# Attention and expert layers in one kernel: high-part products ahead of low-part products in its last stage, and the score factors one slot later

**Profiler page.** The page is one execution under the profiler, slowest core; times in us unless marked ns, Lnnn a source line. Parts: engine busy times, 40 slices in busy tenths (PEclk is TensorE's granted clock), DMA queues, the critical chain, the costliest instruction groups (busy, mean ns, idle before and its releaser), DMA issues.

```text
span 1334.5 us, 26642 instructions
## 1 busy us (share of the span) xinstructions
PE 1315.5 (99%) x10389; PEld 1160.0 (87%) x10389; DVE 764.8 (57%) x2317; ACT 737.5 (55%) x2092; POOL 67.7 (5%) x112
## 2 busy tenths in 40 slices
PE   8999999999999999999999999999999999999988
PEld 8889889988998789988899888998899888998877
DVE  6744556646565555655566465564656654564585
ACT  4366656556465564655555664555655556466522
POOL 0000000000000000010000100001000000001010
PEclk9999999999999999999999999999999999999999
DMA  8321531132123221224112141213212212122100
GB/s 298 122 80 64 143 127 64 64 97 96 48 64 96 80 96 48 70 75 127 64 39 89 64 127 49 68 60 112 96 48 64 80 52 98 59 64 79 49 1 32
DMA packets 51452, 108.47 MB, mean 81 GB/s; under 512 B 8225, under 2 KB 32001, under 8 KB 50689
## 3 DMA queue, kind: packets, MB, share of 16 engines
q1 hardware_dynamic: 51328, 106.77, 24.7%
HBM read 89.98 MB, written 16.78 MB: 80 GB/s over the span
## 4 chain that ended last, share of the span: by engine, by line
PE 93%; DVE 4%; ACT 1%; issue 1%; DMA 0%; SPq 0%; DVEq 0%; ACTq 0%
PE bank L114 64%; PE bank L1053 8%; PE bank L1063 5%; PE bank L1022 3%; PE bank L1163 3%; PE bank L1175 2%; PE bank L1042 2%; PE bank L991 2%; PE bank L1012 1%; PE bank L1117 1%; PE bank L1205 1%; ACT logit L755 1%; PE bank L1029 0%; DMA raw<-in_L_xattn_q_w_dram 0%; PE bank L983 0%
## 5 line engine op out<-in xcount | busy, mean ns | idle before, releaser
L755 ACT ACTIVATE logit<-logit,least 128x64 f32<-128x64 f32 x512 | 171.0, 337 | 180.5 <-DVE least L1562 180.5
L114 PE MATMUL bank<-sv,ct_hi 128*128 128x256 f32 x1024 | 195.8, 290 | 0.0
L114 PE MATMUL bank<-so,ao_hi 128*128 128x256 f32 x1008 | 194.0, 291 | 0.1
L114 PEld LDWEIGHTS bank<-sv,ct_hi 128*128 128x128 f32 x1024 | 158.2, 188 | 13.0 <-issue 10.7
L114 PEld LDWEIGHTS bank<-so,ao_hi 128*128 128x128 f32 x1008 | 153.3, 188 | 7.7 <-issue 7.6
L1053 PEld LDWEIGHTS bank<-pt,v_sb 128*128 128x128 f32 x1024 | 133.2, 191 | 17.3 <-issue 6.8
L773 ACT ACTIVATE v_sb<-bank 128x512 f32<-128x512 f32 x128 | 76.3, 596 | 127.2 <-PE bank L114 127.2
L114 PE MATMUL bank<-sv,ct_lo 128*128 128x256 f32 x512 | 142.9, 279 | 0.0
L114 PE MATMUL bank<-so,ao_lo 128*128 128x256 f32 x504 | 140.5, 279 | 0.0
L1053 PE MATMUL bank<-pt,v_sb 128*128 128x128 f32 x1024 | 135.2, 275 | 4.4 <-issue 4.3
L1550 DVE SCALAR_TENSOR_TENSOR ao_lo<-bank,vecs,ao_hi 128x512 fp32r<-128x512 f32 x126 | 94.6, 751 | 77.3 <-ACT ao_hi L749 77.1
(11 more groups left out here) (239 smaller groups left out, 2592.7 us busy)
## 6 DMA issues: line engine op xcount, KB each, us to landing
sv<-v_scratch SPq DMA_DIRECT2D x56, 512.0 KB, 3.4
so<-o_scratch SPq DMA_DIRECT2D x56, 512.0 KB, 3.3
xin<-in_x_dram SPq DMA_DIRECT2D x8, 512.0 KB, 4.8
cin<-in_ctx_dram SPq DMA_DIRECT2D x32, 128.0 KB, 4.8
xres<-in_x_dram SPq DMA_DIRECT2D x8, 512.0 KB, 4.7
c_scratch<-cs SPq DMA_DIRECT2D x8, 512.0 KB, 4.9
v_scratch<-sv SPq DMA_DIRECT2D x8, 512.0 KB, 2.8
o_scratch<-so SPq DMA_DIRECT2D x8, 512.0 KB, 2.6
```

The costliest lines, as they stand in the source:

```text
L114: last = pe.matmul(out, lhs[a], rhs[b], start=start and n == 0, stop=stop and n == 2, **kw)
L755: last = act.activation(logit[:, h % 2, t, :], logit[:, h % 2, t, :], ACT.Exp, scale=-1.0, bias=least[:, h % 2, t:t + 1], accum_out=rsum[: ...
```

**Timings so far.**

- time, median of 3: 1337.51 us (1336.44 to 1338.62)
- profiled execution: 1337.48 us, span 1334.5 us
- TensorE (PE) matmuls busy: 1315.5 us, 99% of the span
- VectorE (DVE) / ScalarE (ACT) busy: 764.8 us (57%) / 737.5 us (55%)
- 1270 to 1280 us: PE busy, granted clock: 8.94 us, 1.00
- 1280 to 1290 us: PE busy, granted clock: 8.71 us, 1.00
- 1290 to 1300 us: PE busy, granted clock: 8.78 us, 1.00
- 1300 to 1310 us: PE busy, granted clock: 10.00 us, 1.00

**Reference program.**

```python
x = x + tanh(g_xattn[0]) * xattn0(layernorm(x), ctx)      # 16 heads of 128, rms-normed q and k, softmax
x = x + tanh(g_ffn[0]) * ffn0(layernorm(x))               # dense + 8 low-rank experts of rank 16, top 2
x = x + tanh(g_xattn[1]) * xattn1(layernorm(x), ctx)      # per sample: V sigmoid(Q^T K / sqrt(dk))
x = x + tanh(g_ffn[1]) * ffn1(layernorm(x))               # 8 low-rank experts of rank 64, top 1

# ffn0
logits = x @ gate_w.T + gate_b
topk_logits, topk_idx = top_k(logits, 2)
gates = softmax(topk_logits)
out = x @ W.T + b + sum_k gates[k] * (x @ lora_A[e_k].T) @ lora_B[e_k].T
# ffn1
gate = argmax(softmax(x @ Wg.T)); prob_sel = prob[gate]
y = ((x @ A[gate].T) @ Bw[gate].T) * SCALING * prob_sel
```

**Patch.** Three parts. (1) In `end()`, where the last group's turned tokens `x2t` or gated rows `xgt` are multiplied, TensorE waits for the high part alone, does the two matmuls of each product that need only it (`two`), then waits for the low part and does the third (`third`). This is done for the rows of tiles 0 and 1 of the mixture, for the gated products, and for the gates and rows of tile 0 of the last choice, where the gates' third matmuls come ahead of the rows'. The 4, 5 and 4 `awake` matmuls ahead of these places go. (2) VectorE in `end()` writes the low part of `xt1` behind one `chosen_expert` and not behind three, and `context_sum` stands behind `mixture_weights`. (3) In the bodies VectorE does `score_factors` at point (14, "d") and not (14, "c"), that is behind `prob_copy` of head 12; in body 0 the late weight transposes 1 and 2 move by a point with it.

```diff
@@ -113,6 +113,17 @@
     for n, (a, b) in enumerate(((0, 0), (0, 1), (1, 0))):
         last = pe.matmul(out, lhs[a], rhs[b], start=start and n == 0, stop=stop and n == 2, **kw)
     return last
+
+
+def two(pe, out, lhs, rhs, start, low=0):
+
+    for n in range(2):
+        pe.matmul(out, lhs[n * low], rhs[n * (1 - low)], start=start and n == 0, stop=False, skip_group_check=True)
+
+
+def third(pe, out, lhs, rhs, stop, low=0):
+
+    return pe.matmul(out, lhs[1 - low], rhs[low], start=False, stop=stop, skip_group_check=True)
 
 
 def layers(nc, stack, x, ctx, g_xattn, g_ffn, q_w, q_b, ki_w, ki_b, vi_w, vi_b, o_w, o_b, nq_s, nki_s,
@@ -469,7 +480,7 @@
             return [b - 1]
         return [b - 2] if "T" in parts_of(b) and CHOICE_AT.get(name) == (h + H, p) else []
 
-    LATE_AT = {(14, "c"): 0, (14, "d"): 1, (14, "e"): 2, (15, "b"): 3, (15, "c"): 4, (15, "d"): 5, (15, "e"): 6}
+    LATE_AT = {(14, "c"): 0, (14, "e"): 1, (15, "a"): 2, (15, "b"): 3, (15, "c"): 4, (15, "d"): 5, (15, "e"): 6}
 
     def v_half(buf, p, part):
         return buf[:, p % 2, part, :, :]
@@ -1138,15 +1149,15 @@
                 three(pe, dst[:, t % 2 * D:(t % 2 + 1) * D], [v[:, c, t * P:(t + 1) * P] for v in x2t],
                       [v[:, c, C0 + E0:M0] for v in m0t], start=c == 0 and t % 2 == 0, stop=False, skip_group_check=True)
 
-        def mixture_lora(s, dst, t):
+        def mixture_lora(dst, t):
             return three(pe, dst[:, t % 2 * D:(t % 2 + 1) * D], [v[:, t * P:(t + 1) * P] for v in xgt],
-                         [v[:, :] for v in b0t], start=s != LAST and t % 2 == 0, stop=True, skip_group_check=True)
+                         [v[:, :] for v in b0t], start=t % 2 == 0, stop=True, skip_group_check=True)
 
         def mixture(s, j):
             dst = take("lora", j, s)
             pe.wait_ge(xgt_ready.sem, xgt_ready.count(s, 0))
             for t in (2 * j, 2 * j + 1):
-                last = mixture_lora(s, dst, t)
+                last = mixture_lora(dst, t)
             last.then_inc(lora_full.sem, 1)
 
         def affinity(s, t):
@@ -1326,6 +1337,56 @@
             for _ in range(n):
                 pe.matmul(banks[6][:, 0:P], ones[:, :], ident[:, :], start=True, stop=True)
 
+        def first_rows():
+
+            uses = []
+            for t in range(2):
+                dst, cols = take("xa", t, LAST), slice(t * P, (t + 1) * P)
+                uses += [(t, c, dst[:, 0:C0 + E0], [v[:, c, cols] for v in x2t], [v[:, c, 0:C0 + E0] for v in m0t])
+                         for c in range(DC)]
+            pe.wait_ge(xt1_hi_ready.sem, xt1_hi_ready.count(LAST, 0))
+            for t, c, dst, lhs, rhs in uses:
+                two(pe, dst, lhs, rhs, start=c == 0)
+            pe.wait_ge(xt1_ready.sem, xt1_ready.count(LAST, 0))
+            for t, c, dst, lhs, rhs in uses:
+                last = third(pe, dst, lhs, rhs, stop=c == DC - 1)
+                if c == DC - 1:
+                    last.then_inc(xa_full.sem, 1)
+
+        def gated_products(dst):
+
+            def of(t):
+                return (dst[t // 2][:, t % 2 * D:(t % 2 + 1) * D], [v[:, t * P:(t + 1) * P] for v in xgt],
+                        [v[:, :] for v in b0t])
+
+            pe.wait_ge(xgt_hi_ready.sem, xgt_hi_ready.count(LAST, 0))
+            for t in range(NT):
+                two(pe, *of(t), start=False)
+            pe.wait_ge(xgt_ready.sem, xgt_ready.count(LAST, 0))
+            for t in range(NT):
+                last = third(pe, *of(t), stop=True)
+                if t % 2:
+                    last.then_inc(lora_full.sem, 1)
+
+        def last_choice():
+
+            rows, gate = take("h", 0, LAST), take("gt", 0, LAST)[0:E1, :]
+            row_parts = [([v[:, c, 0:P] for v in x2t], [v[:, c, :] for v in a1t]) for c in range(DC)]
+            gate_parts = [([v[:, c, :] for v in g1t], [v[:, c, :] for v in x2t]) for c in range(DC)]
+            pe.wait_ge(xt3_hi_ready.sem, xt3_hi_ready.count(LAST, 0))
+            for c, (lhs, rhs) in enumerate(row_parts):
+                two(pe, rows[:, :], lhs, rhs, start=c == 0)
+            pe.wait_ge(xt3_hi_ready.sem, xt3_hi_ready.count(LAST, 1))
+            for c, (lhs, rhs) in enumerate(gate_parts):
+                two(pe, gate, lhs, rhs, start=c == 0, low=1)
+            pe.wait_ge(xt3_ready.sem, xt3_ready.count(LAST, 1))
+            for c, (lhs, rhs) in enumerate(gate_parts):
+                last = third(pe, gate, lhs, rhs, stop=c == DC - 1, low=1)
+            last.then_inc(gt_full.sem, 1)
+            for c, (lhs, rhs) in enumerate(row_parts):
+                last = third(pe, rows[:, :], lhs, rhs, stop=c == DC - 1)
+            last.then_inc(h_full.sem, 1)
+
         def end():
             for t in range(NT):
                 expert_rows(NEXT, t)
@@ -1335,8 +1396,8 @@
             turned(LAST, "xt1", 0, xn, xt1_full)
             pe.wait_ge(xn1_ready.sem, xn1_ready.count(LAST, 0))
             turned(LAST, "xt1", 1, xn, xt1_full)
-            awake(take("xa", 0, LAST), 4)
-            for t in range(NT):
+            first_rows()
+            for t in range(2, NT):
                 mixture_rows(LAST, t)
             for t in range(NT):
                 expert_turned(NEXT, t)
@@ -1344,12 +1405,7 @@
             for t in range(NT):
                 mixture_base(dst[t // 2], t)
             gated_rows(LAST)
-            awake(take("aff", 0, LAST), 5)
-            pe.wait_ge(xgt_ready.sem, xgt_ready.count(LAST, 0))
-            for t in range(NT):
-                last = mixture_lora(LAST, dst[t // 2], t)
-                if t % 2:
-                    last.then_inc(lora_full.sem, 1)
+            gated_products(dst)
             awake(take("aff", 0, LAST), 4)
             pe.wait_ge(x2_ready.sem, x2_ready.count(LAST, 1))
             awake(take("aff", 0, LAST), 14)
@@ -1367,9 +1423,7 @@
             turned(LAST, "xt3", 0, xn, xt3_full)
             pe.wait_ge(xn3_ready.sem, xn3_ready.count(LAST, 0))
             turned(LAST, "xt3", 1, xn, xt3_full)
-            awake(take("gt", 0, LAST), 4)
-            turned_gates(LAST)
-            expert_rows(LAST, 0)
+            last_choice()
             gate_logits(LAST)
             expert_rows(LAST, 1)
             expert_rows(LAST, 2)
@@ -1794,7 +1848,7 @@
                     square_norms(n)
                 if at == (12, "a"):
                     norm_factors()
-                if at == (14, "c"):
+                if at == (14, "d"):
                     score_factors(n)
             if "W" in parts:
                 if p == "a" and h % 2 == 0 and 2 <= h // 2 + 1 < PAIRS:
@@ -1845,14 +1899,14 @@
             dve.wait_ge(x1_ready.sem, x1_ready.count(LAST, 1))
             scales_at_once(LAST, 0, xres)
             expert_scale(NEXT)
-            for t in range(3):
-                chosen_expert(NEXT, t)
+            chosen_expert(NEXT, 0)
             for j in range(2):
                 turned_low(LAST, "xt1", j, xt1_hi_ready, xt1_ready)
-            chosen_expert(NEXT, 3)
-            context_sum(LAST)
+            for t in range(1, NT):
+                chosen_expert(NEXT, t)
             mixture_choice(LAST)
             mixture_weights(LAST)
+            context_sum(LAST)
             gated_low(LAST)
             dve.wait_ge(x1b_ready.sem, x1b_ready.count(LAST, 0))
             for j in range(2):
```

**Forecast.** The prediction took the bodies as bound by TensorE and the end by a chain through all engines. It summed 3.9 + 1.7 + 0.3 + 1.0 = 6.9 us, so 1330.6 us, range 1328.4 to 1333.6.

**Outcome.** About level: a run takes 0.43% less time than it did.

The changed kernel takes 1332.38 us (1331.10 to 1332.57, 7 runs) against 1338.36 us of the kernel before, timed beside it. The ratio is 0.9957 (95% interval 0.9948 to 0.9967), so it is 5.8 us or 0.4% faster. Gains are worked out from such ratios here, and can differ by a few tenths of a microsecond from the difference of two medians. The profiled execution took 1332.38 us, with a span of 1330.6 us.

A forecast was written before the change was run, and what follows sets the result against it.

The forecast's parts named there:

- The wait ahead of the attend matmuls: In six bodies, 0.72 us each goes as the pt copy ends some 2.3 us earlier: 4.3 us, counted as 3.9.
- a later wait on ScalarE: In the bodies, a little of the 4.3 us may come back, as ScalarE's work doesn't move; so 3.9 us counted.
- The rows of xt1: In the end, low part 1.2 us earlier, 8 of 24 products before it, tiles 2 and 3 wait for banks: 1.7 us.
- The gated products: In the end, 8 of 12 products run while the low part is written: 0.3 us.
- The last choice: In the end, 8 products start 1.3 us earlier and gates come first, but ScalarE's copy is exposed: 1.0 us.
- The context sum: In the end, it fits into the wait for the gated high part and costs nothing.
- The feared loss by the clock: Without thirteen awake matmuls, clock at half from 1300 to 1310 us adds 10 us, about 1340.6 us; chance of slower 0.03.

The follow-up runs named there:

- three awake matmuls put back: The changed kernel with three awake matmuls put back between the transposes of the gated rows and the gated products: 1331.63 us, ratio 0.9951 to the kernel before.

**Why the prediction was right in sum, and where its terms missed.**

The measured gain of 5.8 us has two causes that are independent of each other. In six bodies VectorE no longer does the score factors ahead of the copy that TensorE waits for: this gave 5.2 us, of which body 0 took back 1.7 us. In the end of the program TensorE multiplies the high parts while the low parts are still being written, and VectorE writes the low part of xt1 sooner: together this gave 2.5 us where the clock stayed up. No run undid one of these two alone; the 2.5 us are the sum of three stretches of the traces. With the bodies' part alone the kernel was 3.1 us faster than before (ratio 0.9977, interval 0.9968 to 0.9986), with the end's part alone also 3.1 us (0.9977, same interval). The prediction was 1330.6 us with 3.9 us from the bodies and 3.0 us from the end; 1332.38 us was measured.

That the 3.9 us for the bodies lies so near the measured 3.5 us is in part luck: the gain was counted 1.3 us too small, and a cost of 1.7 us was not seen at all.

- **The wait ahead of the attend matmuls goes: right, its size too small.** The prediction read that VectorE copies the probabilities to pt only behind 2.4 us of score factors and that TensorE stands 0.72 us for the copy, in six bodies, and counted 3.9 us with something given back. In the trace after the copy comes first and none of these waits is left; TensorE starts the attend matmuls 0.24 us behind the last projection matmul's start and not 1.11 us, which is 0.87 us for each body. Where body 0 alone kept its old order, the stretch of all bodies was 5.2 us shorter (1208.9 for 1214.1 us), six times 0.87. From one body to the next it was 158.24 us and not 159.11 us, the same 0.87 us less (158.32 us with the bodies' part alone), so what the prediction took off for a later wait on ScalarE did not come. The Trainium skill's page PSUM — Partial Sum Buffer, section Engine vs sequencer instructions, calls VectorE's queue strict FIFO; the trace agrees: the transposes that the copy reads ran at 1097.55 us, and the copy started at 1100.95 us, when the eight operations ahead of it in the program, begun at 1098.67 us, had run.
- **What body 0 pays: the step that was missed.** The prediction did not look at body 0, where the late weights are transposed at these points. The second of them takes the bank that holds the product of the norms, and can start only when the score factors have read it. They now end at 161.13 us, and TensorE, which would have gone on at 159.5 us, waits until 161.18 us: 1.5 us by the list of waits, 1.7 us by the distance of the starts. With the old order in body 0 alone the wait was gone, the bodies' stretch 1.7 us shorter, and the kernel took 1329.79 us. The bodies were forecast at 3.9 us and gave 5.2 less 1.7, so 3.5 us.
- **The rows of xt1, the turned tokens that the mixture multiplies: right in kind, 1.35 us and not 1.7 us.** The prediction had the low part 1.2 us earlier and tiles 2 and 3 waiting for banks. In the trace the low part is off the chain altogether: the first product starts 0.75 us behind the start of the high part's writing and not 2.45 us, 1.70 us less. Of this 0.36 us goes again between the third products and the 12 products of tiles 2 and 3, where TensorE waits for ScalarE to read the bank (0.29 us and the gaps around it). The prediction had named this wait and counted it too low.
- **The gated products: right without the clock, wrong in the profiled execution.** For the 8 of 12 matmuls that run while the low part is written, 0.3 us was forecast. Where the clock stayed up, the stretch from the xg write to the second residual went from 3.27 to 3.03 us, 0.24 us less. In the profiled execution of the changed kernel it took 3.87 us, as the granted clock was at 0.50 (1.2 GHz) for 3 us and 8 matmuls took 1.87 us and not 1.22 us.
- **The last choice: right.** 1.0 us was forecast; from the last high part to the copy of the gate logits 5.40 us became 4.50 us. The 0.59 us copy of the gates by ScalarE is now on the chain, as forecast.
- **The context sum: right.** It was to cost nothing in the wait for the gated high part. It now ends at 1286.41 us, just before VectorE can write the low part (1286.46 us, 0.03 us behind the end of the high part, as before).
- **The feared loss by the clock: not where it was feared, and not shown to come from this change.** The prediction's way to be slower was that the thirteen awake matmuls go and the clock falls from 1300 to 1310 us, for 10 us more; there the granted clock stayed at 1.00 in all six profiled executions. Short falls ahead of that come with and without these matmuls: with all of them in place and only the bodies changed, the clock was at 0.50 from 1281 to 1284 us; without them, and only body 0 different, it stayed at 1.00 over the same operations with the same waits. The mean granted clock was below 1.000 in 16 of 21 executions of the kernel before, in 6 of 7 of the changed one, in 8 of 11 with the bodies' part alone, in 6 of 11 with the end's part alone, in 1 of 5 with three awake matmuls put back and in 0 of 5 with body 0 as before. In the three profiled executions with a fall it cost 0.5 to 0.9 us of the end, by the stretch from the first residual on with and without it (64.6 against 63.9 us, 62.3 against 61.4 us, and 61.9 against 61.4 us with the end's part alone). What makes it likelier is open; the times with and without the three matmuls (1331.63 and 1332.38 us) don't tell, as their intervals overlap. One thing went along with it: the three profiled executions in which the clock fell are the three that reached their first logits late, at 57.8 to 58.1 us, and the three without a fall reached them at 56.5 to 56.7 us. Six executions are too few to say that one cause stands behind both.

The end by itself thus sums to 1.35 + 0.24 + 0.9 = 2.5 us where the clock stays up, and to 1.6 us in the profiled execution; the timed 3.1 us (1.9 to 4.3 by its interval) holds the first. The executions whose mean granted clock was 1.000 say the same: their median span was 1334.8 us before (5 executions), 1332.2 us with the end's part alone (5), 2.6 us less, and 1331.4 us with the bodies' part alone (3), 3.4 us less.

The spans of the two profiled executions differ by 3.9 us only. Two things lie in between that come with the execution and not with the change. The profiled execution before had 2.98 us of its time outside of the span, and all seven executions of the changed kernel had 1.8 us. And the stretch up to the first logits took 56.5 us before and 57.8 us after, but 56.6 us in the changed kernel with body 0 as before: it varies by execution. Over 21 executions of the kernel before the median span is 1335.5 us, over 7 of the changed one 1330.6 us, 4.9 us less. The median time of these 21 was 1337.51 us, so against them the changed kernel is 5.1 us faster and not 5.8 us.

**What to carry to other kernels.**

An engine works in order, so an operation that nobody needs soon must not stand ahead of one that TensorE is about to wait for; but look at every instance of the point, as the first body had another user of the same bank, and one wait of 1.7 us there took back a third of what six bodies had gained. Read the gain of a removed wait from the starts of the matmuls on both sides (1.11 against 0.24 us) and not from the idle time alone (0.72 us). Where a product is made of parts, doing those that need only the early operand first takes the late operand off the chain, until the next limit, here the reading of the bank, stands in its place.

**What the runs showed of the hardware.**

TensorE's clock can fall from 2.4 to 1.2 GHz within a chain of short dependent steps although TensorE was idle for no more than 1.2 us at a time in the end of the program ahead of the fall: in the changed kernel it stood 0.89 us, did four transposes in 0.63 us, stood 0.69 us, and the granted clock went to 0.50 for about 3 us. With body 0 as before, the same sequence ran 2.9 us earlier (its first product at 1283.59 and not 1286.48 us) and kept 1.00. The Trainium skill, page TensorE: Matmul & The Clock Gate, section Part 1: The HAM clock gate, says that a monitor sets the clock by how busy the array has been recently, at one of two levels, and that the point at which it rises in a run of matmuls varies from run to run. The trace agrees with the two levels, 0.50 and 1.00; the second point fits the pace of the matmuls in the first 10 us, told below, though the granted clock reads 1.00 there. A fall, too, comes in some executions of one kernel and not in others, by the counts above (16 of 21, 6 of 7).

The first 10 us differ by execution as well. The six warm-up matmuls of 128 columns at 6.8 us took 1.63 us after and, at 6.6 us, 0.92 us with body 0 as before, though the windows gave a granted clock of 1.00 for both. The matmuls behind them went on at that pace (4 or 5 and not 7 started in each half microsecond, up to 10.5 us in the changed kernel), and the first logits came 1.2 us later there.
